# First part of chunk 0 rebuilt, and a quarter of the last chunk's evictions moved to VectorE

**Profile.** The page is one execution under the profiler, slowest core; times in us unless marked ns, Lnnn a source line. Parts: engine busy times, 40 slices in busy tenths (PEclk is TensorE's granted clock), DMA queues, the critical chain, the costliest instruction groups (busy, mean ns, idle before and its releaser), DMA issues.

```text
span 719.3 us, 10625 instructions
## 1 busy us (share of the span) xinstructions
PE 706.8 (98%) x3774; PEld 459.0 (64%) x3774; DVE 604.6 (84%) x1206; ACT 538.4 (75%) x1200; POOL 101.8 (14%) x110
## 2 busy tenths in 40 slices
...
DMA packets 8836, 28.27 MB, mean 39 GB/s; under 512 B 1232, under 2 KB 2640, under 8 KB 7760
## 3 DMA queue, kind: packets, MB, share of 16 engines
...
## 4 chain that ended last, share of the span: by engine, by line
PE 93%; ACT 4%; POOL 1%; DMA 1%; DVE 1%; issue 1%; POOLq 0%; SPq 0%; ACTq 0%
PE ps L1134 14%; PE ps L1135 14%; PE ps L1136 14%; PE ps L1108 11%; PE ps L1148 7%; PE ps L1149 7%; PE ps L1150 7%; PE ps L1161 3%; PE ps L1163 3%; PE ps L1173 3%; PE ps L1174 3%; PE ps L1162 2%; ACT room L735 2%; PE ps L1097 1%; PE ps L1099 1%; PE ps L1098 1%
## 5 line engine op out<-in xcount | busy, mean ns | idle before, releaser
L702 ACT ACTIVATE gate<-ps,gate_bias 128x512 f32<-128x512 f32 (+1 forms) x504 | 294.1, 645 | 66.6 <-PE ps L1150 56.6
L1134 PE MATMUL ps<-h_hi,wih_hi 128*128 128x512 f16 (+1 forms) x408 | 142.1, 348 | 0.0
L1135 PE MATMUL ps<-h_lo,wih_hi 128*128 128x512 f16 (+1 forms) x408 | 141.8, 348 | 0.0
L1136 PE MATMUL ps<-h_hi,wih_lo 128*128 128x512 f16 (+1 forms) x408 | 141.8, 348 | 0.0
L640 POOL TENSOR_TENSOR rstd<-ssq,minus_half 128x2 f32<-128x2 f32 x64 | 59.3, 942 | 485.1 <-ACT junk_act L719 484.8
L711 ACT ACTIVATE gate<-cell 128x512 f32<-128x512 f32 (+1 forms) x144 | 83.9, 589 | 42.6 <-DVE cell L893 27.6
L1148 PE MATMUL ps<-prev_hi,whh_hi 128*128 128x512 f16 (+1 forms) x288 | 99.8, 347 | 0.0
L1149 PE MATMUL ps<-prev_lo,whh_hi 128*128 128x512 f16 (+1 forms) x288 | 99.8, 347 | 0.0
L1150 PE MATMUL ps<-prev_hi,whh_lo 128*128 128x512 f16 (+1 forms) x288 | 99.8, 347 | 0.0
L735 ACT ACTIVATE room<-ps,rstd 128x384 f32<-128x384 f32 x128 | 77.0, 601 | 15.0 <-POOL rstd L640 14.8
L1134 PEld LDWEIGHTS ps<-h_hi,wih_hi 128*128 128x128 f16 x408 | 39.9, 98 | 39.9 <-issue 6.9
...
## 6 DMA issues: line engine op xcount, KB each, us to landing
...
```

The lines of the kernel that those rows point to most:

```text
L702: nc.scalar.activation(gate[c % STREAMS][slot_of(unit)][:, g, 0:w], ps[:, BANKS["x", c, unit][j], 0:w], ACT.Tanh if g == GG else ACT.Sigmo ...
L1134: nc.tensor.matmul(o, w_hi[:, g, :], x_hi, start=True, stop=False)
L1135: nc.tensor.matmul(o, w_hi[:, g, :], x_lo, start=False, stop=False)
L1136: last = nc.tensor.matmul(o, w_lo[:, g, :], x_hi, start=False, stop=s == 0)
```

**Old kernel.**

| | before |
|---|---|
| median of 3 runs | 723.76 us (722.54 to 723.99) |
| profiled execution, its time / its span | 721.19 / 719.3 us |
| PE busy | 706.8 us, 98% |
| VectorE (DVE) busy | 604.6 us, 84% |
| ScalarE (ACT) busy | 538.4 us, 75% |
| GpSimd (POOL) busy | 101.8 us, 14% |
| chain that ended last | PE 93%, ACT 4%, POOL 1%, DVE 1% |

**Task.**

```python
h = relu(einsum('ts,bsh->bth', adj, x @ Wg0 + bg0))      # two graph layers
h = relu(einsum('ts,bsh->bth', adj, h @ Wg1 + bg1))
for p in 1..4:                                           # LSTM over windows of p steps
    wins = h[:, :nw*p].reshape(B*nw, p, H)
    h = h.at[:, arange(nw)*p + p-1].set(lstm_last(Wih[p-1], Whh[p-1], ..., wins))
x = layernorm(x + h)                                     # x: (128, 128, 128) f32
x = layernorm(x + diag/upper/lower(adj) products of x @ W[0..2] + bias)
```

**Change tried.** In the first half of chunk 0, ScalarE copies the sums of gz by quads of 4 batches into `y` in fp32 (zf), and gh is one fp32 product for each quad with the unsplit Wg0; zl/0.0 is gone. A sigmoid stands first on ScalarE. The loads of bg0, Wg0, Wg1 and bg1 come ahead of xg/0.1, and ld/.3 ahead of xg/1.1. b1 and gz/0.1 follow gh/0.0; gz/0.1 uses banks 4 and 5. wh and wl (splits of the LSTM weights) move to later places. In chunk 7 the last batch of each quad (7, 3, f, b) is evicted by VectorE (eg) instead of ScalarE (ev).

```diff
 SP
-ld/.adj xf/0.0 xg/0.0 xg/0.1 ld/.bg ld/.w ld/.l1 ld/.2 xg/1.0 xg/1.1 ld/.3 ld/.4
+ld/.adj xf/0.0 xg/0.0 ld/.bg ld/.w xg/0.1 ld/.l1 ld/.2 xg/1.0 ld/.3 xg/1.1 ld/.4
 PE
-gz/0.0:01 b0/.:2 b1/.:3 gh/0.0:01 gz/0.1:23 gy/0.0:01 gh/0.1:23 gk/0.0:01 ...
+gz/0.0:01 b0/.:2 gh/0.0:01 b1/.:3 gz/0.1:45 gy/0.0:01 gh/0.1:23 gk/0.0:01 ...
 ...
 w/7.6:6 w/7.7:4 w/7.4:1 w/7.5:5 a/6.84:7 w/7.2:0 w/7.3:6 w/7.0:4 w/7.1:7 a/7.44:1
 w/7.d:5 w/7.c:6 w/7.e:2 w/7.f:3 a/7.04:4 w/7.9:7 w/7.a:0 w/7.b:1 w/7.8:6 a/7.c2:3 a/7.e2:2 a/7.a2:5 a/7.82:4
 ACT
-ez/0.0 wh/.2 ez/0.1 wh/.3 ek/0.0 wh/.4 ez/1.0 ek/0.1 act/0.100g ...
+zf/0.0 zf/0.1 ez/0.1 wh/.2 ek/0.0 ez/1.0 wh/.3 ek/0.1 wh/.4 act/0.100g ...
 ...
-sq/7.4 sq/7.5 ev/7.6 ev/7.7 ev/7.4 ev/7.5 sq/7.3 sq/7.2 sq/7.0 sq/7.1 ev/7.3 ev/7.2 ev/7.0 ev/7.1 sq/7.c
-sq/7.d sq/7.e sq/7.f ev/7.d ev/7.c ev/7.f ev/7.e sq/7.b sq/7.a sq/7.8 sq/7.9 ev/7.a ev/7.b ev/7.8 ev/7.9
+sq/7.4 sq/7.5 ev/7.6 ev/7.4 ev/7.5 sq/7.3 sq/7.2 sq/7.0 sq/7.1 ev/7.2 ev/7.0 ev/7.1 sq/7.c
+sq/7.d sq/7.e sq/7.f ev/7.d ev/7.c ev/7.e sq/7.b sq/7.a sq/7.8 sq/7.9 ev/7.a ev/7.8 ev/7.9
 DVE
-bb/. zl/0.0 bc/. wg/. gb/. eh/0.0 wl/.2 zl/0.1 ey/0.0 eh/0.1 wl/.3 ey/0.1 el/0.0 wc/. zl/1.0 el/0.1 wl/.4
+wg/. bb/. eh/0.0 bc/. gb/. zl/0.1 ey/0.0 eh/0.1 wl/.2 el/0.0 ey/0.1 zl/1.0 wc/. el/0.1 wl/.3 ... wl/.4
 ...
-o/6.c4 rr/7.44 ss/6.84 vv/7.44 ss/7.44 o/6.84 rr/7.04 o/7.44 vv/7.04 ss/7.04 rr/7.c2 rr/7.e2 o/7.04 vv/7.c2
-ss/7.c2 vv/7.e2 ss/7.e2 rr/7.a2 o/7.c2 vv/7.a2 rr/7.82 ss/7.a2 o/7.e2 vv/7.82 ss/7.82 o/7.a2 o/7.82
+o/6.c4 eg/7.7 rr/7.44 ss/6.84 vv/7.44 ss/7.44 o/6.84 eg/7.3 rr/7.04 o/7.44 vv/7.04 ss/7.04 rr/7.c2 eg/7.f rr/7.e2
+o/7.04 vv/7.c2 ss/7.c2 vv/7.e2 ss/7.e2 eg/7.b rr/7.a2 o/7.c2 vv/7.a2 rr/7.82 ss/7.a2 o/7.e2 vv/7.82 ss/7.82 o/7.a2 o/7.82
```

```diff
+def by_dve(chunk, b):
+    return chunk in DUAL and b % QUAD == QUAD - 1          # DUAL = (CHUNKS - 1,)
 def reader(token, j):
+    if token == ("gz", 0, "0"):
+        return ("zf", 0, str(j)), "zf_ready"
+    if kind == "w" and by_dve(chunk, int(what, 16)):
+        return ("eg", chunk, what), "g_dve_ready"
 ACT
+            act.wait_ge(masks_made, 3)
+            nc.scalar.activation(ssq1[:, 0:1], root_eps[:, 0:1], ACT.Sigmoid)
+                elif kind == "zf":
+                    q = int(what)
+                    if q == 0:
+                        act.wait_ge(first_quad, 1)
+                    elif at := fresh("gcn_sums", ("gz", 0, "0")):
+                        act.wait_ge(S["gcn_sums"], at)
+                    nc.scalar.activation(y[:, q * QUAD:(q + 1) * QUAD, :],
+                                         gcn_bank(("gz", 0, "0"))[:, q * QUAD:(q + 1) * QUAD, :],
+                                         ACT.Copy).then_inc(S["zf_ready"], 1)
 DVE
+                elif kind == "eg":
...
+                    nc.vector.tensor_scalar(gs[:, slot, b % QUAD, 0:3, :].rearrange("t k d -> t (k d)"), sums[:, 0:3 * D],
+                                            rstd1[:, b:b + 1], None, ALU.mult)
+                    nc.vector.tensor_scalar(gs[0:T - 1, slot, b % QUAD, 3, :], sums[0:T - 1, 3 * D:4 * D],
+                                            rstd1[0:T - 1, b:b + 1], None, ALU.mult).then_inc(S["g_dve_ready"], 1)
 PE, gh
+                            if (c, half) == (0, 0):
+                                if at := fresh("zf_ready", ("zf", 0, str(k))):
+                                    pe.wait_ge(S["zf_ready"], at)
+                                last = nc.tensor.matmul(ps[:, bank, :], wg0_sb[:, :], y[:, some, :], start=True, stop=True)
+                                continue
```

More of the change, by code:

```diff
@@ L19 @@
 HALVED = ()
+DUAL = (CHUNKS - 1,)
 FINAL = ("430", "432", "433")
@@ L37 @@
     "SP": """
-        ld/.adj xf/0.0 xg/0.0 xg/0.1 ld/.bg ld/.w ld/.l1 ld/.2 xg/1.0 xg/1.1 ld/.3 ld/.4 ld/.post xt/0. xg/2.0
+        ld/.adj xf/0.0 xg/0.0 ld/.bg ld/.w xg/0.1 ld/.l1 ld/.2 xg/1.0 ld/.3 xg/1.1 ld/.4 ld/.post xt/0. xg/2.0
         xg/2.1 xg/3.0 xg/3.1 xg/4.0 xt/1. xg/4.1 xg/5.0 st/0.08 xg/5.1 xt/2. st/0.88 xg/6.0 xg/6.1 st/1.08 xt/3.
@@ L43 @@
     "PE": """
-        gz/0.0:01 b0/.:2 b1/.:3 gh/0.0:01 gz/0.1:23 gy/0.0:01 gh/0.1:23 gk/0.0:01 gy/0.1:23 gz/1.0:45 gk/0.1:23
+        gz/0.0:01 b0/.:2 gh/0.0:01 b1/.:3 gz/0.1:45 gy/0.0:01 gh/0.1:23 gk/0.0:01 gy/0.1:23 gz/1.0:45 gk/0.1:23
         x/0.100:670 gh/1.0:45 gz/1.1:23 x/0.102:167 x/0.101:045 x/0.103:230 gy/1.0:45 gh/1.1:67 wp/.:1 gk/1.0:45
@@ L87 @@
     "ACT": """
-        ez/0.0 wh/.2 ez/0.1 wh/.3 ek/0.0 wh/.4 ez/1.0 ek/0.1 act/0.100g act/0.100i act/0.100o ez/1.1 th/0.100
+        zf/0.0 zf/0.1 ez/0.1 wh/.2 ek/0.0 ez/1.0 wh/.3 ek/0.1 wh/.4 act/0.100g act/0.100i act/0.100o ez/1.1 th/0.100
         act/0.101g act/0.102g act/0.101i act/0.102i act/0.101o act/0.102o th/0.101 th/0.102 act/0.103g act/0.103i
@@ L172 @@
     """,
     "DVE": """
-        bb/. zl/0.0 bc/. wg/. gb/. eh/0.0 wl/.2 zl/0.1 ey/0.0 eh/0.1 wl/.3 ey/0.1 el/0.0 wc/. zl/1.0 el/0.1 wl/.4
[L175 to L227, removed]
-        fc/5.430 c/5.430 h/5.430 eh/7.0 rr/3.84 vv/3.44 el/6.1 ss/3.44 zl/7.1 o/3.44 c/6.103 hm/6.103 c/6.102
@@ L229 @@
-        hc/6.103 h/6.103 hm/6.102 ey/7.0 hc/6.102 eh/7.1 uh/4.88 h/6.102 ul/4.88 c/6.201 rr/3.c4 el/7.0 ey/7.1
-        hm/6.201 c/6.200 u/5.08 hc/6.201 u/5.88 el/7.1 h/6.201 c/7.100 c/7.101 vv/3.84 hm/7.100 hm/7.101 ss/3.84
-        hc/7.101 hc/7.100 h/7.101 h/7.100 o/3.84 ig/6.211 hm/6.200 fc/6.211 hc/6.200 c/6.211 h/6.200 hm/6.211
-        hc/6.211 h/6.211 rr/4.04 c/7.102 vv/3.c4 c/7.103 ss/3.c4 hm/7.102 hm/7.103 hc/7.102 hc/7.103 o/3.c4 h/7.102
-        h/7.103 ig/6.210 fc/6.210 c/6.210 c/7.201 hm/6.210 uh/5.08 hc/6.210 ul/5.08 c/7.200 vv/4.04 rr/4.44 ss/4.04
@@ L234 @@
-        h/6.210 hm/7.201 hm/7.200 o/4.04 vv/4.44 hc/7.201 ss/4.44 h/7.201 rr/4.84 hc/7.200 o/4.44 h/7.200 c/6.301
-        c/6.300 hm/6.301 hm/6.300 hc/6.301 hc/6.300 h/6.301 h/6.300 ig/7.211 fc/7.211 c/7.211 hm/7.211 hc/7.211
-        ig/6.310 h/7.211 fc/6.310 c/6.310 hm/6.310 ig/6.311 hc/6.310 fc/6.311 h/6.310 uh/5.88 c/6.311 ul/5.88
-        rr/4.c4 hm/6.311 hc/6.311 h/6.311 ig/7.210 fc/7.210 c/7.210 hm/7.210 hc/7.210 h/7.210 ig/6.321 fc/6.321
-        c/6.321 ig/6.320 hm/6.321 fc/6.320 hc/6.321 c/6.320 h/6.321 c/7.301 hm/6.320 hc/6.320 hm/7.301 h/6.320
@@ L239 @@
-        vv/4.c4 hc/7.301 ss/4.c4 h/7.301 c/7.300 c/6.400 hm/7.300 o/4.c4 hm/6.400 hc/7.300 hc/6.400 h/7.300 h/6.400
-        ig/7.311 fc/7.311 c/7.311 hm/7.311 hc/7.311 h/7.311 ig/7.310 fc/7.310 c/7.310 hm/7.310 hc/7.310 h/7.310
-        ig/6.410 fc/6.410 c/6.410 hm/6.410 hc/6.410 ig/7.321 h/6.410 fc/7.321 c/7.321 hm/7.321 ig/7.320 hc/7.321
-        fc/7.320 h/7.321 c/7.320 hm/7.320 hc/7.320 h/7.320 ig/6.420 fc/6.420 c/6.420 c/7.400 hm/6.420 hc/6.420
-        hm/7.400 h/6.420 hc/7.400 vv/4.84 h/7.400 ss/4.84 rr/5.44 o/4.84 ig/6.430 fc/6.430 c/6.430 h/6.430 u/6.08
@@ L244 @@
-        ig/7.410 uh/6.08 fc/7.410 ul/6.08 c/7.410 rr/5.04 vv/5.44 hm/7.410 ss/5.44 hc/7.410 vv/5.04 h/7.410 ss/5.04
-        rr/5.c4 o/5.44 u/6.88 o/5.04 ig/7.420 fc/7.420 c/7.420 uh/6.88 ul/6.88 hm/7.420 vv/5.c4 hc/7.420 ss/5.c4
-        rr/5.84 h/7.420 vv/5.84 ss/5.84 o/5.c4 rr/6.44 o/5.84 ig/7.430 fc/7.430 c/7.430 h/7.430 u/7.84 u/7.04
-        vv/6.44 uh/7.04 rr/6.04 ul/7.04 ss/6.44 u/7.44 vv/6.04 o/6.44 rr/6.c4 ss/6.04 uh/7.44 uh/7.84 ul/7.44
-        ul/7.84 vv/6.c4 o/6.04 ss/6.c4 rr/6.84 u/7.c4 uh/7.c4 vv/6.84 ul/7.c4 o/6.c4 rr/7.44 ss/6.84 vv/7.44 ss/7.44
@@ L249 @@
-        o/6.84 rr/7.04 o/7.44 vv/7.04 ss/7.04 rr/7.c2 rr/7.e2 o/7.04 vv/7.c2 ss/7.c2 vv/7.e2 ss/7.e2 rr/7.a2 o/7.c2
-        vv/7.a2 rr/7.82 ss/7.a2 o/7.e2 vv/7.82 ss/7.82 o/7.a2 o/7.82
+        wg/. bb/. eh/0.0 bc/. gb/. zl/0.1 ey/0.0 eh/0.1 wl/.2 el/0.0 ey/0.1 zl/1.0 wc/. el/0.1 wl/.3 eh/1.0 c/0.100
+        wl/.4 zl/1.1 hm/0.100 hc/0.100 h/0.100 c/0.101 c/0.102 hm/0.101 hm/0.102 ey/1.0 hc/0.102 hc/0.101 h/0.102
+        h/0.101 eh/1.1 ws/. el/1.0 zl/2.0 c/0.200 ey/1.1 hm/0.200 c/0.103 hc/0.200 c/1.100 h/0.200 hm/0.103 hm/1.100
@@ new lines @@
+        hc/0.103 hc/1.100 h/0.103 h/1.100 c/1.101 hm/1.101 ig/0.210 hc/1.101 fc/0.210 h/1.101 c/0.210 c/0.201 eh/2.0
+        hm/0.210 hm/0.201 hc/0.210 hc/0.201 el/1.1 h/0.210 h/0.201 ey/2.0 zl/2.1 c/0.300 hm/0.300 hc/0.300 h/0.300
+        ig/0.211 fc/0.211 c/0.211 hm/0.211 hc/0.211 ig/0.310 h/0.211 fc/0.310 c/0.310 el/2.0 hm/0.310 c/0.301
+        hc/0.310 h/0.310 hm/0.301 hc/0.301 c/1.102 h/0.301 c/1.103 hm/1.102 hc/1.102 hm/1.103 h/1.102 hc/1.103
+        h/1.103 ig/0.311 fc/0.311 c/0.311 ig/0.320 hm/0.311 fc/0.320 hc/0.311 c/0.320 h/0.311 c/1.200 hm/0.320
@@ new lines @@
+        hc/0.320 h/0.320 c/1.201 hm/1.200 hc/1.200 hm/1.201 h/1.200 ig/0.321 fc/0.321 hc/1.201 c/0.321 h/1.201
+        hm/0.321 hc/0.321 h/0.321 ig/1.210 fc/1.210 c/1.210 c/0.400 hm/1.210 hc/1.210 hm/0.400 h/1.210 hc/0.400
+        h/0.400 ig/1.211 fc/1.211 c/1.211 c/1.300 hm/1.211 hc/1.211 hm/1.300 h/1.211 hc/1.300 h/1.300 ig/0.410
+        fc/0.410 c/0.410 c/1.301 hm/0.410 hc/0.410 hm/1.301 h/0.410 hc/1.301 ig/1.310 h/1.301 fc/1.310 c/1.310
```

(61 more changed lines are left out.)

42 lines of the change are left out of this document (33 added, 9 removed), and 4 rows, old and new, of the table n.

**Predicted.** The prediction took PE's chain to bound the kernel until about 678 us, then the hand-over of the last banks between ScalarE, VectorE and PE. It summed 723.8 - 2.9 (front) + 2.6 (end) = 723.5 us, range 721.0 to 725.8.

**Effect.** New time over old: 1.0048, so close to no change.

The changed kernel takes 726.99 us (median of 6 runs, 725.17 to 728.21) beside 722.85 us before (6 runs, 721.57 to 723.99): ratio 1.0048, 95% interval 1.0028 to 1.0067. A second set gave 728.19 us (4 runs) beside 722.84 (13 runs): 1.0073 (1.0045 to 1.0100). The change makes the kernel slower by about half a per cent.

The account below looks back on a forecast made before the run.

Parts of the forecast that it names:

- 2.9 us gained at the front: First steps of chunk 0: gk/0.1 begins near 21.1 instead of 24.05 us, 2.9 us earlier.
- 2.6 us lost at the end: Last banks of chunk 7: the end comes 2.6 us later than before, measured from PE's last LSTM unit.
- both hand-overs: Chunk 7: VectorE frees banks 4 and 6 late; w/7.0 moves from 697.14 to near 699.0, w/7.c starts after 700.83.
- the step that ends near 698.3: VectorE's o/6.c4, ahead of the eviction that frees bank 4: ends at 697.65 + 0.69 = 698.3 us.
- the step ahead of the second eviction: VectorE's o/6.84, ahead of the eviction that frees bank 6: ended at 702.6 us before, later now, no amount given.
- the two fp32 products do not cost the same as the six: PE at gh/0.0: two fp32 products cost 2 x 0.86 = 1.72 us, about as much as the six split ones.
- The wait of 0.62 us before gk/0.1: Front of chunk 0: the 0.62 us that gk/0.1 waited goes, as the next weights are no longer split ahead.
- should carry this to its end: PE, dense behind gk/0.1, should keep the 2.9 us gained there until its own end.
- The forecast's slower case: Front gains only 1.5 us, a later wait taking the rest; VectorE evictions cost 4 us: 726.3 us; slower, chance 0.22.

Follow-up runs that it names:

- the six idle products: The kernel before, with 6 products of zeros on PE ahead of gh/0.0 and all waits kept: 723.18 us beside 722.84, ratio 0.9995.
- The first part alone: The change with only its rebuilt start of chunk 0; chunk 7 evicted by ScalarE as in the kernel before: 719.58 us beside 724.98, ratio 0.9913.

**Why the kernel became slower, and where the prediction failed.**

The forecast was 723.5 us, no change that matters, as 2.9 us gained at the front less 2.6 us lost at the end; the time was 726.99.

**The main cause.** In chunk 7 the sums of w/7.7 and w/7.3 stand in PSUM banks that PE needs again at once, for w/7.0 and w/7.c. The change gives their eviction to VectorE and puts it behind other steps of VectorE's in-order list. PE therefore waits 1.88 and 2.50 us for the banks, and ScalarE waits for PE's sums. From PE's last LSTM product on, the end of the kernel takes 44.0 us instead of 38.9 where TensorE's clock stays up, and 45.6 and 47.2 in the two traces of the change, where it falls behind the waits. With these evictions alone the kernel took 729.09 us against 724.98. With the whole change, but two evictions moved forward in VectorE's list and no instruction added or removed, it took 720.73 us, 0.9929 of before, and the end 40.1 us: nearly all of the loss is the place in the list, and at most 1.2 us of it the work.

**Right:** the direction of both hand-overs. That bank 4 would be free only after the step that ends near 698.3 and bank 6 only behind a later one was forecast, with w/7.0 near 699.0; measured from the last LSTM product it came at 699.2 (702.92 - 681.04 + 677.29, in the run with the evictions alone).

**Wrong, the step that failed:** the term of 2.6 us for the end was too small; it measured 5.1 us at a full clock and 7.4 between the traces of before and after (47.18 - 39.75). Two things were missing. First, the delay was not carried whole from the first bank to the second. The forecast said that the step ahead of the second eviction, which ended at 702.6 before, would end later, but gave no time for it. It stands behind a step of VectorE that needs a sum which PE makes only after w/7.0. So the two waits add up, and w/7.c came at 705.6 on the same scale (709.34 - 681.04 + 677.29), 4.8 us later than the 700.83 of before, where w/7.0 was 2.0 us late. VectorE's eviction of one batch, 0.87 us (697.75 to 698.62) where the step from 698.3 to 699.0 leaves 0.7, is a small part of it. Second, nothing in the sum was for TensorE's clock. Its granted level dropped to 1.2 GHz behind the waits, once in one trace of the change (45.6 us) and twice in the other (47.2, with a third fall near its end). With PE kept busy by idle products through the same waits it stayed at 2.4 GHz behind them, and the end took 44.4 us. The Trainium skill, "TensorE: Matmul & The Clock Gate" (Part 1, What's actually happening), says that the engine is throttled by default and that its activity releases the throttle. The traces agree in part, with 1.00 where PE was filled and 0.57 to 0.85 behind the waits of the change; but with the evictions alone PE waited as long (1.89 and 2.51 us) and the clock stayed at 1.00, so what decides whether it falls is not shown.

**Mis-sized, but small:** the front. gk/0.1 began 2.34 us earlier (21.71 against 24.05), not 2.9. gh/0.0 began at 8.37 and not at 8.15, since ScalarE's second quad copy ran from 7.67 for 0.60 us. From its start to the next graph step (gz/0.1) PE then took 2.01 us (8.37 to 10.38) where the six split products had taken 1.46 (10.62 to 12.08): the two fp32 products do not cost the same as the six, and the bias step b1 now stands between. The wait of 0.62 us before gk/0.1 went, as forecast.

**Hidden by the trace of before:** that PE "should carry this to its end". Between the two traces the lead of 2.3 us shrinks to 0.5 between 305 and 319 us, because one GpSimd power took 3.05 us in the trace after and 1.26 in the trace of before. All seven later traces, also the two with the old first part, show 3.05 there, so this is not the change's doing: it was the trace of before that was lucky. Against the trace of the old kernel with the six idle products, which had the same 3.05, the lead is carried whole: 24.65 - 21.71 = 2.94 us at gk/0.1 and 679.74 - 676.78 = 2.96 at the last LSTM product. So the traced sum is 719.3 - 2.3 + 1.8 + 7.4 = 726.2 us, the span after. The forecast's slower case, 726.3 us (a front of 1.5 us, with the rest lost to a later wait, and 4 us lost at the end), came near the measured time partly by luck: the later wait that the traces show is not the change's doing, and nothing in the 4 us stood for the clock.

**Open:** the two parts do not add up in the timed runs. The first part alone gained 5.4 us (719.58 against 724.98) where the trace has 2.3, the evictions alone cost 4.1, and yet the change as a whole lost 4.1. A part of this goes with the clock. In that set the one run of the old kernel at a mean granted clock of 0.999 took 722.24 us, only 2.7 above the first part alone, and the five at 0.990 to 0.992 took 725.45 to 727.62. In the other set the old kernel's times do not follow the clock so (721.84 us at 1.000, but 721.25 at 0.995). The old first part lost 1.9 us to a lower clock in one trace, but idle products that kept PE busy there did not make the old kernel faster (723.18 against 722.84). What the rest is, the runs do not tell.
